# Cross-attention and MoE on eight cores: one load queue, centring ahead of the transpose, two means on GpSimd

## The chip, the cores and the metric

One Trainium2 chip, all 8 cores. Each core runs the same program on its own part of the work; no core waits for another. The metric is the device time in microseconds (us) of the slowest core. Engines: TensorE (PE in the profile; PEld is its weight load), VectorE (DVE), ScalarE (ACT), GpSimd (POOL) and SyncE (SP), which here only issues loads and the store.

## What is computed

A layer norm, cross-attention with 16 heads of 8 columns and a mask, a projection with a residual, a second layer norm, and a gated FFN with 32 experts (the best 8 of the best 2 of 4 groups) and a shared one. Cut to what matters:

```python
def layernorm(x):                      # x: (4, 256, 128)
    return (x - mean(x)) / sqrt(var(x) + 1e-5)
Q, K, V = heads(layernorm(x) @ w_q.T), heads(ctx @ w_k.T), heads(ctx @ w_v.T)
scores = einsum('bhqd,bhkd->bhqk', Q, K) / sqrt(8)
scores = where(mask == 0, -1e9, scores)            # mask: (4, 256, 256), int32
x1 = x + merge(softmax(scores) @ V) @ w_o.T + b_o
h = layernorm(x1)
w = top8_of_top2_groups(sigmoid(h @ gate_w.T) + gate_bias)
out = x1 + sum_e w[e] * mlp_e(h) + shared_mlp(h)
```

## The kernel before

**Work of a core.** A core takes 128 queries of one batch and all 16 heads, with the 256 keys of that batch. Everything is fp32 with 128 partitions, except the mask bias (bf16). There are no loops over tiles: each engine has its list of instructions in one block, and semaphores order the engines against each other.

**Loads.** SP issues x, `qpack` (the identity of 128x128, four columns `place_rows` that say which partitions belong to which head of a group, and the Q weights), the mask (int32, 128x256), `vpack` (V weights, output weights `wo`, router weights), the rows (output bias and router bias, one row read into 128 partitions), and the FFN weights gate, up, down (1088 KB each). ScalarE issues `kpack` (context transposed and the K weights), on its own queue. The lines are 214 to 221 and 454.

**Head.** VectorE takes the mean and the variance of x (L511 to L513), GpSimd makes `rstd` by a power (L235), VectorE makes `xn = (x - mean) * rstd` (L515) and the bf16 identity (L518). TensorE runs nine matmuls on ones (`keep_awake`, L327, 512 columns), the K product (L332), four more such fillers, the transpose of xn (L336); VectorE copies it scaled (L537); then the Q product (L338). VectorE places it (L522): a row group of 32 partitions holds four heads, and `q_placed` holds Q four times, each time with all but one head's rows zero, so that a matmul over 32 rows gives the scores of one head. GpSimd makes the bias from the mask (L238): -2^100 where the mask is 0.

**Attention.** 8 units of two heads. For each: TensorE puts the bias into PSUM with the identity (`masked`, L262) and adds the scores (`batch_scores`, L275); VectorE takes the row maximum of both heads, negated (`row_max`, L528); ScalarE takes the two exponentials with their sums (L466); TensorE transposes them (L289); VectorE or ScalarE copies them out (L534, L558, L472); TensorE adds up values (L316). VectorE's order is written by hand: row maxima 0 to 3, placing V (L549), then maxima and copies in turn, then at the end two `bn_stats` and two `bn_aggr` for the means of `xb` (x plus output bias) and of `wo` (L578 to L584), the reciprocals of the sums (L563, L564), and the last copies.

**After attention.** `xb` and `wo` are centred by GpSimd (L246, L249) so that TensorE can form the centred and transposed x1 at once (L381, L385) while the variance of x1 is still being made. Then the router and the FFN: up products (L410), gate products (L402), the weighting, the down products (L428).

Of the kernel before, what the change touches and what calls it, by code (L numbers as in the profile page):

```python
# [21 lines left out]
P = 128  # L22
# [29 lines left out]
WARM, FILL_COUNT = 9, 4  # L52


CTX0, WK0, KPACK = 0, S, S + P
ID0, PLACE0, WQ0, QPACK = 0, P, P + GH, P + GH + P
# [8 lines left out]
def build(nc, x, kpack, qpack, vpack, rows, mask, wgT, wuT, wdT, out):  # L65
    with ExitStack() as ctx:
        def sb(name, shape, dt=F32):
            return ctx.enter_context(nc.sbuf_tensor(name, shape, dt))
# [10 lines left out]
        q_in = sb("q_in", [P, QPACK])  # L79
# [21 lines left out]
        xn, xnT, xb = sb("xn", [P, D]), sb("xnT", [P, P]), sb("xb", [P, D])  # L101
# [10 lines left out]
        xb_stats, xb_mean_var, xb_centred = sb("xb_stats", [P, 6]), sb("xb_mean_var", [P, 2]), sb("xb_centred", [P, D])  # L112
        wo_stats, wo_mean_var, wo_centred = sb("wo_stats", [P, 6]), sb("wo_mean_var", [P, 2]), sb("wo_centred", [P, D])
# [22 lines left out]
        d_x, d_k, d_q = sem("loaded_x"), sem("loaded_k"), sem("loaded_q")  # L136
# [3 lines left out]
        pool_set = sem("pool_set")  # L140
        identb_ready, bias_ready, xb_ready = sem("identb_ready"), sem("bias_ready"), sem("xb_ready")
# [3 lines left out]
        xn_ready, xnT_ps, xnT_ready = sem("xn_ready"), sem("xnT_ps"), sem("xnT_ready")  # L145
# [11 lines left out]
        xb_stats_ready, xb_mean_ready, xb_centred_ready = sem("xb_stats_ready"), sem("xb_mean_ready"), sem("xb_centred_ready")  # L157
        wo_stats_ready, wo_mean_ready, wo_centred_ready = sem("wo_stats_ready"), sem("wo_mean_ready"), sem("wo_centred_ready")
# [17 lines left out]
        xnT_place, q_place = t_ps[:, 1, 0:P], t_ps[:, 1, P:2 * P]  # L176
# [50 lines left out]
        def _(pool):  # L227
            nc.gpsimd.memset(minus_half[:, :], -0.5)
            nc.gpsimd.memset(v_wide[:, :, :], 0.0)
# [14 lines left out]

            pool.wait_ge(xb_mean_ready, 1)
            nc.gpsimd.tensor_scalar(xb_centred[:, :], xb[:, :], xb_mean_var[:, 0:1], None,  # L246
                                    ALU.subtract).then_inc(xb_centred_ready, 1)
            pool.wait_ge(wo_mean_ready, 1)
            nc.gpsimd.tensor_scalar(wo_centred[:, :], wo, wo_mean_var[:, 0:1], None,  # L249
# [10 lines left out]
        def _(pe):  # L260
            def mask_bias(place, heads):
                nc.tensor.matmul(place, identb[:, :], bias[:, :].unsqueeze(1).broadcast_to([P, heads, S]),  # L262
                                 start=True, stop=False, skip_group_check=True)

            def batch_scores(b, groups):

                if b:
                    pe.wait_ge(q_placed_ready, 2)
                else:
                    pe.wait_ge(kT_ready, 1)  # L270
                    pe.wait_ge(q_placed_ready, 1)
# [75 lines left out]
            pe.wait_ge(q_placed_ready, UH)  # L347
# [152 lines left out]
        def _(dve):  # L500
# [11 lines left out]
            link(nc.vector.bn_aggr(mean_var[:, :], stats[:, :]))  # L512
            nc.vector.tensor_scalar(vareps[:, :], mean_var[:, 1:2], EPS, None, ALU.add).then_inc(var_ready, 1)  # L513
# [204 lines left out]
```

## Time and profile before

| | us |
|---|---|
| Median of 3 runs (39.19 to 39.42) | 39.33 |
| The profiled execution, its own time | 39.21 |
| Span of its slowest core (core 6) | 37.3 |
| Spans of its cores | 36.2 to 37.3 |
| TensorE busy in that span | 33.2 (89%) |
| VectorE busy | 22.1 (59%) |
| ScalarE busy | 16.1 (43%) |
| GpSimd busy | 6.4 (17%) |

The span runs from the first to the last instruction of a core; the time holds also what lies around it. All times in rows are counted from the start of the core's own span. TensorE's matmuls are pipelined, so its busy time is not its load at full rate. In a row of the timeline, the bracket says how long the engine had been idle and what ended that.

### The profile page before, as it was taken

The page shows a single profiled execution, that of the slowest core. Times are in us where ns is not written, and L with a number is a line of the kernel's source. Part 1 is how long each engine was busy: PE and PEld are TensorE (multiplying, and loading weights), DVE is VectorE, ACT ScalarE, POOL GpSimd, SP SyncE. Part 2 cuts the span into 40 slices and gives each one's busy share as a digit, 9 for nine tenths or more (in the row PEclk, how much of TensorE's full clock was granted, in tenths as well). Part 3 has the DMA queues.
Part 4 walks back from the last instruction along what each step waited for, and adds up shares of the span by engine and source line. Part 5 has one row for each costly group of instructions (what it writes and reads, how often), then busy time and mean ns, then how long its engine had stood idle before and what let it go on. Part 6 is the DMA issues. An engine that isn't in the chain of part 4 may idle for free.

```text
span 37.3 us, 746 instructions; the slowest of 8 cores (36.2 to 37.3 us)
## 1 busy us (share of the span) xinstructions
PE 33.2 (89%) x273; PEld 23.9 (64%) x273; DVE 22.1 (59%) x70; ACT 16.1 (43%) x50; POOL 6.4 (17%) x15
## 2 busy tenths in 40 slices
PE   1999999959999999999999969999999979999500
PEld 1333152244667557896659749999999959999300
DVE  0006230038099999999997352488885789796300
ACT  0780004000019999999990031795406594000000
POOL 4900504700040000000191006000000019100000
PEclk9999999999999999999999999999999999999999
DMA  0087878878979999998620000001000000000011
GB/s 0 13 263 243 69 123 63 57 79 234 301 289 308 364 308 308 308 345 364 261 83 28 0 0 0 0 0 26 0 0 0 0 0 0 0 0 0 0 40 31
DMA packets 1443, 4.21 MB, mean 113 GB/s; under 512 B 160, under 2 KB 1056, under 8 KB 1056
## 3 DMA queue, kind: packets, MB, share of 16 engines
q1 hardware_dynamic: 1296, 3.97, 39.2%
q10 hardware_dynamic: 144, 0.20, 1.6%
q8 instruction: 2, 0.03, 0.3%
q14 instruction: 1, 0.01, 0.1%
HBM read 4.10 MB, written 0.07 MB: 112 GB/s over the span
## 4 chain that ended last, share of the span: by engine, by line
PE 65%; DVE 24%; ACT 2%; issue 2%
PE s_ps L327 14%; DVE minus_top L528 12%; PE o_ps L428 10%; PE s_ps L410 10%; PE t_ps L402 10%; DVE probT L534 6%; PE o_ps L316 4%; PE t_ps L332 3%; PE s_ps L275 3%; PE s_ps L262 2%; ACT gate L497 2%; PE t_ps L338 1%; PE s_ps L378 1%; PE t_ps L393 1%; DVE v_wide L549 1%
## 5 line engine op out<-in xcount | busy, mean ns | idle before, releaser
L466 ACT ACTIVATE prob<-s_ps,minus_top 128x256 f32<-128x256 f32 x14 | 6.5, 506 | 4.7 <-DVE minus_top L528 4.7
L327 PE MATMUL s_ps<-const-bfloat16-1.0 128*32 128x512 bf16 x13 | 5.4, 582 | 0.8 <-PEq L710 0.8
L528 DVE TENSOR_REDUCE minus_top<-s_ps 128x2 f32<-128x512 f32 x7 | 4.4, 681 | 1.2 <-PE s_ps L275 1.2
L402 PE MATMUL t_ps<-x2T,wg_sb 128*128 128x128 f32 x34 | 4.5, 278 | 0.2 <-ACT gate L497 0.2
L402 PEld LDWEIGHTS t_ps<-x2T,wg_sb 128*128 128x128 f32 x34 | 4.1, 192 | 0.4 <-ACT gate L497 0.4
L327 PEld LDWEIGHTS s_ps<-const-bfloat16-1.0 128*32 128x32 bf16 x13 | 1.6, 133 | 3.8 <-issue 3.8
L428 PE MATMUL o_ps<-wd_sb,hid 128*128 128x128 f32 x34 | 4.0, 276 | 0.0
L410 PE MATMUL s_ps<-x1cT,wu_sb 128*128 128x128 f32 x32 | 3.9, 278 | 0.0
L428 PEld LDWEIGHTS o_ps<-wd_sb,hid 128*128 128x128 f32 x34 | 3.9, 192 | 0.0
L497 ACT ACTIVATE gate<-t_ps 128x512 f32<-128x512 f32 (+2 forms) x6 | 2.7, 472 | 2.6 <-PE t_ps L402 2.6
L410 PEld LDWEIGHTS s_ps<-x1cT,wu_sb 128*128 128x128 f32 x32 | 3.7, 192 | 0.0
L275 PE MATMUL s_ps<-kT,q_placed 32*128 32x256 f32 x28 | 3.4, 401 | 0.0
L466 ACT ACTIVATION_READ_ACCUMULATOR prob<-s_ps,minus_top 128x1 f32 x14 | 3.4, 240 | 0.0
L608 DVE TENSOR_TENSOR hid<-gw_sb,s_ps 128x512 f32<-128x512 f32 (+1 forms) x5 | 2.8, 580 | 0.4 <-POOL gw_sb L257 0.3
L275 PEld LDWEIGHTS s_ps<-kT,q_placed 32*128 32x128 f32 x28 | 2.1, 184 | 1.3 <-issue 1.2
L289 PE MATMUL t_ps<-q_in,prob 128*128 128x128 f32 x16 | 2.6, 285 | 0.0
L616 DVE TENSOR_TENSOR gw_sb<-s_ps,gate 128x512 f32<-128x512 f32 (+1 forms) x4 | 2.2, 554 | 0.6 <-ACT gate L497 0.6
L257 POOL TENSOR_TENSOR gw_sb<-gate,up_sb 128x512 f32<-128x512 f32 x1 | 1.3, 1276 | 7.4 <-ACT gate L497 7.4
L289 PE MATMUL s_ps<-q_in,prob 128*128 128x128 f32 x16 | 2.4, 280 | 0.0
L289 PEld LDWEIGHTS t_ps<-q_in,prob 128*128 128x128 f32 x16 | 1.7, 140 | 1.0 <-DVE v_wide L549 0.4
L316 PE MATMUL o_ps<-probT,v_wide 128*32 128x128 f32 x64 | 2.3, 277 | 0.0
L262 PE MATMUL s_ps<-bias,identb 128*128 128x512 bf16 x7 | 2.2, 379 | 0.0
(106 smaller groups left out, 44.2 us busy)
## 6 DMA issues: line engine op xcount, KB each, us to landing
wg_sb<-in_wgT SPq DMA_DIRECT2D x1, 1088.0 KB, 11.5
wu_sb<-in_wuT SPq DMA_DIRECT2D x1, 1088.0 KB, 14.4
wd_sb<-in_wdT SPq DMA_DIRECT2D x1, 1088.0 KB, 16.5
k_in<-in_kpack ACTq DMA_DIRECT2D x1, 192.0 KB, 2.7
v_in<-in_vpack SPq DMA_DIRECT2D x1, 144.0 KB, 5.1
q_in<-in_qpack SPq DMA_DIRECT2D x1, 130.0 KB, 2.6
mask_sb<-in_mask SPq DMA_DIRECT2D x1, 128.0 KB, 4.5
row_sb<-in_rows SPq DMA_DIRECT2D x1, 80.0 KB, 7.9
```

The costliest lines, as they stand in the source:

```text
L262: nc.tensor.matmul(place, identb[:, :], bias[:, :].unsqueeze(1).broadcast_to([P, heads, S]), start=True, stop=False, skip_group_check=True)
L275: last = nc.tensor.matmul(s_place(BATCH * b + j, i), q_placed[rows_of, UH * b + i, :], kT[rows_of, :], start=False, stop=True, skip_group_ ...
L289: last = nc.tensor.transpose(t_place(u, i)[:, c, :], prob[:, u, i, c * P:(c + 1) * P], ident)
L316: last = nc.tensor.matmul(o_ps[ROWS * r:ROWS * (r + 1), 0:P], v_wide[:, c, slot * P + ROWS * r:slot * P + ROWS * (r + 1)], probT[:, u, c, ...
L327: nc.tensor.matmul(bank[0:ROWS, :], ones[:, 0:ROWS], ones, start=True, stop=True, skip_group_check=True)
L402: last = nc.tensor.matmul(g_place(k)[:, i * P:(i + 1) * P], wg_sb[:, (first + i) * P:(first + i + 1) * P], x2T[:, :], start=True, stop=True)
L410: last = nc.tensor.matmul(u_place(k)[:, i * P:(i + 1) * P], wu_sb[:, (first + i) * P:(first + i + 1) * P], (x1cT if k else x2T)[:, :], sta ...
L428: last = nc.tensor.matmul(o_ps[:, 0:D], hid[:, k, i * P:(i + 1) * P], wd_sb[:, first + i, :], start=(k == 0), stop=(k == NFG - 1 and i == ...
L466: nc.scalar.activation(prob[:, u, i, :], s_place(u, i), ACT.Exp, bias=minus_top[:, h:h + 1], accum_out=z[:, r, slot:slot + 1]).then_inc(p_ ...
L497: nc.scalar.activation(gate[:, k, 0:count * P], g_place(k), ACT.Silu).then_inc(gate_ready, 1)
L528: nc.vector.tensor_reduce(minus_top[:, UH * u:UH * (u + 1)], s_bank(u).rearrange("q (i k) -> q i k", k=S), AX.X, ALU.max, negate=True).the ...
L608: nc.vector.tensor_tensor(hid[:, k, 0:count * P].rearrange("f (i t) -> f i t", t=P), gw_sb[:, k, 0:count * P].rearrange("f (i t) -> f i t" ...
```

## The change

1. The K pack moves from ScalarE's queue to SP's, behind x, and takes in the Q weights and `place_rows`; `qpack` is gone. The up weights are issued ahead of the gate weights.
2. The identity is not loaded: GpSimd makes both identities, fp32 and bf16, with `affine_select` from a tile of ones, ahead of its other memsets.
3. VectorE only centres x (`xc`). The raw centred x is transposed and goes through the Q product. `rstd` is transposed too, spread over all columns, and comes in when Q is placed: one `scalar_tensor_tensor` for each of four placements, (Q times place_rows) times rstdT. The factor 1/sqrt(8) is in `place_rows`. ScalarE copies xcT and rstdT out of PSUM.
4. The bias is made by VectorE, between the statistics of x and the placing.
5. TensorE runs 7 warm-up matmuls, not 9, and no fillers. In the first four units the bias of unit 0 comes before the scores, the bias of units 1 to 3 after all the scores (`BIAS_LATER`).
6. The means of `xb` and `wo` are made by GpSimd, by adding halves: 128 columns to 64, 32, and so on to 1, from step 32 on for both at once. VectorE's four instructions for them are gone, and its copy of unit 5 stands ahead of the reciprocals.

```diff
-WARM, FILL_COUNT = 9, 4
+WARM = 7
+BIAS_LATER = (1, 2, 3)
...
             sp.dma_start(x_sb[:, :], x).then_inc(d_x, 16)
-            sp.dma_start(q_in[:, :], qpack).then_inc(d_q, 16)
+            sp.dma_start(k_in[:, :], kpack).then_inc(d_k, 16)
             sp.dma_start(mask_sb[:, :], mask).then_inc(d_mask, 16)
             sp.dma_start(v_in[:, :], vpack).then_inc(d_v, 16)
             sp.dma_start(row_sb[:, :], rows.partition_broadcast(P)).then_inc(d_rows, 16)
+            sp.dma_start(wu_sb[:, :], wuT).then_inc(d_wu, 16)
             sp.dma_start(wg_sb[:, :], wgT).then_inc(d_wg, 16)
-            sp.dma_start(wu_sb[:, :], wuT).then_inc(d_wu, 16)
...
+            nc.gpsimd.memset(all_ones[:, :], 1.0).then_inc(ones_set, 1)
             nc.gpsimd.memset(minus_half[:, :], -0.5)
+            pool.wait_ge(ones_set, 1)
+            nc.gpsimd.affine_select(out=ident, in_=all_ones[:, :], pattern=[[-1, P]], compare_op=ALU.is_equal, fill=0.0,
+                                    base=0, channel_multiplier=1).then_inc(ident_set, 1)
...
-            pool.wait_ge(d_mask, 16)
-            nc.gpsimd.tensor_scalar(bias[:, :], mask_sb[:, :], 0.0, MASKED, ALU.is_equal,
-                                    ALU.mult).then_inc(bias_ready, 1)
+            half = D // 2
+            pool.wait_ge(d_v, 16)
+            nc.gpsimd.tensor_tensor(halves[:, 1, :], wo[:, 0:half], wo[:, half:D], ALU.add).then_inc(halved, 1)
...
+            while half > 1:
+                half //= 2
+                pool.wait_ge(halved, steps)
+                nc.gpsimd.tensor_tensor(halves[:, :, 0:half], halves[:, :, 0:half], halves[:, :, half:2 * half],
+                                        ALU.add).then_inc(halved, 1)
+                steps += 1
...
-                if b:
-                    pe.wait_ge(q_placed_ready, 2)
-                else:
-                    pe.wait_ge(kT_ready, 1)
-                    pe.wait_ge(q_placed_ready, 1)
+                pe.wait_ge(kT_ready, 1)
                 for i in range(UH):
+                    pe.wait_ge(q_placed_ready, UH * b + i + 1)
...
-            for u in range(BATCH):
-                masked(u)
+            masked(0)
             batch_scores(0, range(BATCH))
+            for u in BIAS_LATER:
+                mask_bias(s_bank(u), UH, later=True).then_inc(s_ready[u], 1)
...
+            nc.vector.tensor_scalar(xc[:, :], x_sb[:, :], mean_var[:, 0:1], None, ALU.subtract).then_inc(xc_ready, 1)
             nc.vector.tensor_scalar(vareps[:, :], mean_var[:, 1:2], EPS, None, ALU.add).then_inc(var_ready, 1)
...
+            dve.wait_ge(d_mask, 16)
+            nc.vector.tensor_scalar(bias[:, :], mask_sb[:, :], 0.0, MASKED, ALU.is_equal, ALU.mult).then_inc(bias_ready, 1)
+
+            def place_queries(t):
+                nc.vector.scalar_tensor_tensor(out=q_placed[:, t, :], in0=q_place, scalar=place_rows[:, t:t + 1], in1=rstdT[:, :],
+                                               op0=ALU.mult, op1=ALU.mult).then_inc(q_placed_ready, 1)
```

TensorE's head, from the warm-up to the V product. In a row: line, operation, out<-in and the shape. `t_ps`, `s_ps` and `o_ps` are PSUM, `k_in` and `q_in` the loaded packs. Before:

```order
L327 MATMUL s_ps<-const-bfloat16-1.0 32x512 x9
L332 MATMUL t_ps<-k_in 128x256
L327 MATMUL s_ps<-const-bfloat16-1.0 32x512 x4
L336 MATMUL t_ps<-q_in,xn 128x128
L338 MATMUL t_ps<-xnT,q_in 128x128
L262 MATMUL s_ps<-bias,identb 128x512 x4
L275 MATMUL s_ps<-kT,q_placed 128x256 x8
L349 MATMUL t_ps<-v_in,k_in 128x128 x2
```

and in the changed kernel:

```order
L342 MATMUL s_ps<-const-bfloat16-1.0 32x512 x7
L348 MATMUL t_ps<-ident,xc 128x128
L350 MATMUL t_ps<-k_in 128x256
L352 MATMUL o_ps<-ident,rstd 128x128
L354 MATMUL t_ps<-xcT,k_in 128x128
L279 MATMUL s_ps<-bias,identb 128x512
L289 MATMUL s_ps<-kT,q_placed 128x256 x8
L279 MATMUL s_ps<-bias,identb 128x512 x3
L365 MATMUL t_ps<-v_in,k_in 128x128 x2
```

Four fillers are gone, two transposes (centred x, rstd) stand where one was, the first of them ahead of the K product, and three of four biases stand behind the scores.

VectorE's head, from the statistics of x to placing V. Before:

```order
L511 BN_STATS stats<-x_sb 128x6
L512 BN_AGGR mean_var<-stats 128x2
L513 TENSOR_SCALAR vareps<-mean_var 128x1
L515 TENSOR_SCALAR xn<-x_sb,mean_var,rstd 128x128
L518 CAST identb<-q_in 128x128
L537 TENSOR_SCALAR xnT<-t_ps 128x128
L522 TENSOR_TENSOR q_placed<-t_ps,q_in 128x256 x2
L528 TENSOR_REDUCE minus_top<-s_ps 128x2 x4
L549 COPY v_wide<-t_ps 128x4x4x8 x2
```

and in the changed kernel:

```order
L530 BN_STATS stats<-x_sb 128x6
L531 BN_AGGR mean_var<-stats 128x2
L532 TENSOR_SCALAR xc<-x_sb,mean_var 128x128
L533 TENSOR_SCALAR vareps<-mean_var 128x1
L535 TENSOR_SCALAR bias<-mask_sb 128x256
L538 SCALAR_TENSOR_TENSOR q_placed<-t_ps,k_in,rstdT 128x128 x4
L543 TENSOR_REDUCE minus_top<-s_ps 128x2 x4
L563 COPY v_wide<-t_ps 128x4x4x8 x2
```

The bias stands between the statistics and the placements; the copy out of the transpose and the cast of the identity have left VectorE.

## Rows read from the trace of the kernel before

**Rows 1.** The cores: span and mean granted TensorE clock.
```profile
core 3: 37.1 us, clock 1.000
...
core 6: 37.3 us, clock 1.000
core 7: 36.2 us, clock 1.000
```

**Rows 2.** The chain of waits, core 6: start us, length us, engine, output, line.
```profile
5.92 1.31 PE s_ps L327 x4
...
17.38 0.20 DVE xb_stats L578
...
18.45 0.07 DVE wo_mean_var L584
```

**Rows 3.** Timeline of core 6: start us, length us, engine, line, operation.
```profile
6.15 1.09 POOL L238 TENSOR_SCALAR bias<-mask_sb 128x256 bf16<-128x256 int32 x1 [1.72 <-DMA mask_sb<-in_mask]
...
10.31 1.88 DVE L528 TENSOR_REDUCE minus_top<-s_ps 128x2 f32<-128x512 f32 x3 [1.16 <-PE s_ps L275]
```

**Rows 4.** Timeline of core 3, its head.
```profile
3.86 0.29 DVE L511 BATCH_NORM_STATS2 stats<-x_sb 128x6 f32<-128x128 f32 x1 [3.86 <-DMA x_sb<-in_x]
...
4.52 0.70 PE L332 MATMUL t_ps<-k_in 128*128 128x256 f32 x2
...
6.75 1.09 POOL L238 TENSOR_SCALAR bias<-mask_sb 128x256 bf16<-128x256 int32 x1 [1.49 <-DMA mask_sb<-in_mask]
6.83 0.49 PE L338 MATMUL t_ps<-xnT,q_in 128*128 128x128 f32 x2 [0.38 <-DVE xnT L537]
...
7.98 1.02 PE L262 MATMUL s_ps<-bias,identb 128*128 128x512 bf16 x4 [0.67 <-POOL bias L238]
8.94 1.15 PE L275 MATMUL s_ps<-kT,q_placed 32*128 32x256 f32 x16
...
10.10 2.48 DVE L528 TENSOR_REDUCE minus_top<-s_ps 128x2 f32<-128x512 f32 x4 [1.99 <-PE s_ps L275]
```

**Rows 5.** Timeline of core 7, its head.
```profile
3.91 0.29 DVE L511 BATCH_NORM_STATS2 stats<-x_sb 128x6 f32<-128x128 f32 x1 [3.91 <-DMA x_sb<-in_x]
4.24 0.18 DVE L512 BATCH_NORM_AGGREGATE mean_var<-stats 128x2 f32<-128x6 f32 x1
...
9.14 2.48 DVE L528 TENSOR_REDUCE minus_top<-s_ps 128x2 f32<-128x512 f32 x4 [1.16 <-PE s_ps L275]
```

**Rows 6.** Groups by line, core 6: busy us, mean ns of one, idle before.
```profile
L522 DVE TENSOR_TENSOR q_placed<-t_ps,q_in 128x256 f32<-128x256 f32 x2 | 0.8, 420 | 0.6 <-PE t_ps L338 0.6
L515 DVE TENSOR_SCALAR xn<-x_sb,mean_var,rstd 128x128 f32<-128x128 f32 x1 | 0.3, 347 | 0.7 <-POOL rstd L235 0.7
L336 PE MATMUL t_ps<-q_in,xn 128*128 128x128 f32 x1 | 0.3, 328 | 0.0
L592 DVE TENSOR_TENSOR oT<-o_ps,zT 128x128 f32<-128x128 f32 x1 | 0.3, 291 | 0.8 <-PE o_ps L316 0.8
```

**Rows 7.** Stretches, core 6: busy PE, PEld, DVE, ACT, POOL; PEclk, DMA share, GB/s.
```profile
2.80:3.20 0.40, 0.40 (x2) 0.15 (x1) 0.16 (x1) 0.00 (x0) 0.00 (x0) 1.00 0.94 321
8.20:19.00 10.80, 10.73 (x94) 6.91 (x91) 9.41 (x23) 7.96 (x34) 0.91 (x2) 1.00 0.88 296
```

**Rows 8.** The page of core 6: GB/s of its loads in 40 slices of 0.93 us.
```profile
GB/s 0 13 263 243 69 123 63 57 79 234 301 289 308 364 308 308 308 345 364 261 83 28 0 0 0 0 0 26 0 0 0 0 0 0 0 0 0 0 40 31
```

**Rows 9.** Timeline of TensorE, core 6, the centred x and the FFN's start.
```profile
21.19 0.39 PE L381 MATMUL t_ps<-q_in,xb_centred 128*128 128x128 f32 x2
...
22.68 1.14 PE L410 MATMUL s_ps<-x1cT,wu_sb 128*128 128x128 f32 x8
```

**Rows 10.** GpSimd: a group of core 6, and the xb row of core 4's timeline.
```profile
L235 POOL TENSOR_TENSOR rstd<-vareps,minus_half 128x1 f32<-128x1 f32 x1 | 0.5, 548 | 2.1 <-DVE vareps L513 2.1
...
11.45 0.45 POOL L243 TENSOR_TENSOR xb<-x_sb,row_sb 128x128 f32<-128x128 f32 x1 [4.22 <-DMA row_sb<-in_rows]
```

**Rows 11.** One line, core 6, the fillers: ns min/median/max, first and last start.
```profile
L327 PE MATMUL s_ps<-const-bfloat16-1.0 x13: 378/633/635, 0.8 to 6.8; 128*32 128x512 bf16 x13
```

More of the change, by code:

```diff
@@ L62, in head_at, with build @@
     return GH * (u % BATCH) + UH * (u // BATCH) + i
-def build(nc, x, kpack, qpack, vpack, rows, mask, wgT, wuT, wdT, out):
+def build(nc, x, kpack, vpack, rows, mask, wgT, wuT, wdT, out):
     with ExitStack() as ctx:
@@ L227, in _ @@
         def _(pool):
+            nc.gpsimd.memset(all_ones[:, :], 1.0).then_inc(ones_set, 1)
             nc.gpsimd.memset(minus_half[:, :], -0.5)
+            pool.wait_ge(ones_set, 1)
+            nc.gpsimd.affine_select(out=ident, in_=all_ones[:, :], pattern=[[-1, P]], compare_op=ALU.is_equal, fill=0.0,
+                                    base=0, channel_multiplier=1).then_inc(ident_set, 1)
+            nc.gpsimd.affine_select(out=identb[:, :], in_=all_ones[:, :], pattern=[[-1, P]], compare_op=ALU.is_equal, fill=0.0,
+                                    base=0, channel_multiplier=1).then_inc(ident_set, 1)
             nc.gpsimd.memset(v_wide[:, :, :], 0.0)
@@ L243, in _ @@
             nc.gpsimd.tensor_tensor(xb[:, :], x_sb[:, :], bo_rows, ALU.add).then_inc(xb_ready, 1)
-            pool.wait_ge(xb_mean_ready, 1)
-            nc.gpsimd.tensor_scalar(xb_centred[:, :], xb[:, :], xb_mean_var[:, 0:1], None,
+            pool.wait_ge(xb_ready, 1)
+            nc.gpsimd.tensor_tensor(halves[:, 0, :], xb[:, 0:half], xb[:, half:D], ALU.add).then_inc(halved, 1)
+            steps = 2
+            while half > 1:
[4 more added lines that the diff above has]
+                steps += 1
+            pool.wait_ge(halved, steps)
+            nc.gpsimd.tensor_scalar(means[:, :], halves[:, :, 0], 1.0 / D, None, ALU.mult).then_inc(means_ready, 1)
+            pool.wait_ge(means_ready, 1)
+            nc.gpsimd.tensor_scalar(xb_centred[:, :], xb[:, :], means[:, 0:1], None,
                                     ALU.subtract).then_inc(xb_centred_ready, 1)
-            pool.wait_ge(wo_mean_ready, 1)
-            nc.gpsimd.tensor_scalar(wo_centred[:, :], wo, wo_mean_var[:, 0:1], None,
+            nc.gpsimd.tensor_scalar(wo_centred[:, :], wo, means[:, 1:2], None,
                                     ALU.subtract).then_inc(wo_centred_ready, 1)
@@ L260, in _, with mask_bias @@
         def _(pe):
-            def mask_bias(place, heads):
-                nc.tensor.matmul(place, identb[:, :], bias[:, :].unsqueeze(1).broadcast_to([P, heads, S]),
-                                 start=True, stop=False, skip_group_check=True)
+            def mask_bias(place, heads, later=False):
+                return nc.tensor.matmul(place, identb[:, :], bias[:, :].unsqueeze(1).broadcast_to([P, heads, S]),
+                                        start=not later, stop=later, skip_group_check=True)
             def batch_scores(b, groups):
-                if b:
-                    pe.wait_ge(q_placed_ready, 2)
-                else:
-                    pe.wait_ge(kT_ready, 1)
-                    pe.wait_ge(q_placed_ready, 1)
+                pe.wait_ge(kT_ready, 1)
                 for i in range(UH):
+                    pe.wait_ge(q_placed_ready, UH * b + i + 1)
                     for j in groups:
@@ L275, in batch_scores @@
                         last = nc.tensor.matmul(s_place(BATCH * b + j, i), q_placed[rows_of, UH * b + i, :], kT[rows_of, :],
-                                                start=False, stop=True, skip_group_check=True)
-                        if i == UH - 1:
+                                                start=(i == 0 and BATCH * b + j in BIAS_LATER),
+                                                stop=(BATCH * b + j not in BIAS_LATER), skip_group_check=True)
+                        if i == UH - 1 and BATCH * b + j not in BIAS_LATER:
                             last.then_inc(s_ready[j], 1)
@@ L534, in turned_copy @@
                 nc.vector.tensor_copy(probT[:, u, :, :].rearrange("k c q -> k (c q)"), t_bank(u)).then_inc(pT_dve, 1)
-            dve.wait_ge(xnT_ps, 1)
-            nc.vector.tensor_scalar(xnT[:, :], xnT_place, QSCALE, None, ALU.mult).then_inc(xnT_ready, 1)
+            dve.wait_ge(rstdT_ready, 1)
             dve.wait_ge(q_ps, 1)
-            place_queries(0)
-            place_queries(1)
+            for t in range(GH):
+                place_queries(t)
             def place_values():
@@ L705 @@
             "x": a["x"][b, q],
[L706 removed]
+            "kpack": np.concatenate([a["ctx_1024"][b].T, a["L0_xattn_w_k"].T, a["L0_xattn_w_q"].T, places], 1),
             "mask": a["mask_BxSxS2_ik0"][b, q],
@@ L710 @@
     nc = bacc.Bacc("TRN2", target_bir_lowering=False, num_devices=1)
-    names = ("x", "kpack", "qpack", "vpack", "rows", "mask", "wgT", "wuT", "wdT")
+    names = ("x", "kpack", "vpack", "rows", "mask", "wgT", "wuT", "wdT")
     args = [nc.dram_tensor(f"in_{n}", maps[0][f"in_{n}"].shape, mybir.dt.from_np(maps[0][f"in_{n}"].dtype),
```

78 lines of the change are left out of this document (32 added, 46 removed).

## The prediction

> **What bounds the kernel now.** I read the list of cores first [rows 1]: 36.2 to 37.3 us, the slowest is core 6. The profiled execution took 39.21 us, so 1.88 us lie outside core 6's span of 37.33; the median of the three runs is 39.33, 0.12 more. The sum below is made against the 39.21.
>
> Then the chain of waits of core 6 [rows 2]. Its head is TensorE: the warm-up matmuls and the K product, four more fillers of 1.31 us until 7.23, the transpose, the Q product, the mask bias, the scores. Then VectorE's row maxima begin, and from there it goes through attention and the FFN without a DMA in it. So I looked for a fixed point: the first row maximum. It starts at 10.31 on core 6, 10.10 on core 3 and 9.14 on core 7 [rows 3 to 5], and the spans (37.3, 37.1 and 36.2, [rows 1]) end 27.0 us after it on all three. **All that the cores differ by, and all that the head of this change can win, is when the first row maximum starts.**
>
> What sets that start differs. On core 6 it is the fillers: the transpose comes after them, while the bias was made by 7.24, before the Q product had begun [rows 2, 3]. On core 3 it is the mask: GpSimd waited 1.49 us for it, made the bias from 6.75 to 7.84, and TensorE stood idle 0.67 us for it [rows 4]. Mask to first maximum is 10.10 - 6.75 = 3.35 us there. Core 7 got its mask early but x only at 3.91 [rows 5].
>
> **The sum, on core 3, where the mask is latest.**
>
> *Bias from GpSimd (1.09 us, [rows 4]) to VectorE.* No row has VectorE reading int32. Ends: 0.35, its tensor_scalar of half as many elements, and 0.70, twice that [rows 6]. I take 0.42, the row of as many elements (one placement of 128x256, [rows 6]). It stands before the placements in VectorE's own order, so the whole attention head now waits for the mask there.
>
> *Placing Q.* Before, two of 128x256, half of 0.76 each; now four of 128x128 with a PSUM input, each like oT's 0.29 long [rows 6] and so at most 0.29 apart. Only the first is on the path: 0.29. The second is there before TensorE has put out its first four scores. The fourth ends 1.16 after the first began at the latest, while the first maximum comes 0.29 + 1.16 after it; nothing is lost.
>
> *Scores.* TensorE needs the bias, kT and the first placement. From the first score to the first row maximum is 10.10 - 8.94 = 1.16 us [rows 4]. Of the four bias matmuls (the scores start 0.96 after the first of them) three now stand behind the scores, where VectorE is busy with a maximum of some 0.6 for each (three in 1.88, [rows 3]). They leave the path.
>
> Sum: mask 6.75 + 0.42 + 0.29 + 0.05 for the two handovers + 1.16 = 8.67 for the first maximum instead of 10.10: **1.43 us gained**. Core 6 by the same sum starts at 8.07 (2.24 gained), so core 3 becomes the slowest: 8.67 + 27.0 = 35.7, against 37.33 a gain of 1.63.
>
> *Is the rest of the head under that cover?* Core 3: x 3.86, mean 0.51 later, centred 0.35 later, transpose 0.33, then the K product 0.70, the transpose of rstd 0.33, the Q product 0.49 [rows 4, 6]: Q at 6.57; rstd goes after the centring, 0.35 later than now, ready 5.4, turned by TensorE at 5.9, copied by ScalarE at 6.25, kT behind it at 6.6. The bias is ready at 7.17: slack 0.6. Without it (mask early) this chain is next late, see core 7 below.
>
> *GpSimd's new start.* A 128x128 memset, two selects, then the v_wide memset before rstd. No row has affine_select; ends 0.1 and 1.09 each, the bias's [rows 3]. GpSimd waited 2.1 us for rstd's input on core 6 [rows 10], and that input now comes another 0.35 later, behind the centring: room for 2.3 us of selects and memset at the upper end. Nothing on the path.
>
> *The loads.* x, then the K pack with Q's weights and the placing rows (258 KB) on SP's queue; the mask stays third. Ahead of it stood 64 + 130 + 192 = 386 KB over two queues, now 322. In 2.80 to 3.20 the engines were 0.94 busy at 321 GB/s [rows 7], so 64 KB is 0.2 us. Ends: -0.2 if all share the engines; +0.4 if a queue has its own share (128 KB more ahead on SP's). I take -0.2, as the engines were full. On this the Trainium skill, "DMA: Bandwidth & Descriptors", section "Issuing engines are not separate DMA queues", says that all queues interleave on the same 16 engines and a second issuer saves only issue time; by it the end is -0.2, by a reading with separate shares the sum would be 0.6 higher.
>
> *Weights.* Gate and up change places. All loads, the down weights with them, were in by the 22nd slice, 20.5 us [rows 8], and a third of the weights by far earlier. The first are needed at 22.68 [rows 9], 1.6 to 2.2 less now. Nothing.
>
> *The two means.* Four instructions leave VectorE, 0.20 the first and 0.07 the last in the chain, 0.55 together [rows 2]. But ScalarE was busy 7.96 us between 8.20 and 19.00, which is its exponentials without a gap and two copies [rows 7]; the reciprocal needs the last one's sum. The probT copy of unit 5 (0.60) moves ahead of it and fills the gap; zinv is up to 0.1 later, the last copies 0.4 earlier, and TensorE's sum over values waits for both. I book 0, ends +0.1 and -0.2. Without ScalarE's cover the 0.55 would count. GpSimd has instead eight small operations and the two centrings after the rows land, 11.45 at the latest (core 4) [rows 10]. A small one costs between nothing and 0.55 (rstd's power), a centring 0.45 to 0.55 (the xb addition, half the bias): 11.45 + 0.45 + up to 4.4 + between 0.9 and 1.1 = 12.8 to 17.4. The product that takes the centred x came 21.19 - 10.31 = 10.88 us after the first maximum [rows 3, 9], so 18.9 or later now. Hidden by 1.5 at least.
>
> Total: 39.21 - 1.63 - 0.20 = 37.38, and with the 0.12 of the median **37.5 us**.
>
> **Rivals.**
> *The Q chain decides (A).* If the masks land by 6, the cores with a late x set the end. Core 7: 3.91 + 0.51 + 0.35 + 0.33 + 0.70 + 0.33 + 0.49 = Q at 6.62; + 0.29 + 0.05 + 1.16 = 8.12, span 35.1, time 37.0. For: core 7's mask never kept GpSimd waiting. Against: on cores 3 and 6 it landed at 6.75 and 6.15.
>
> *TensorE's clock (B).* Of 13 equal fillers most take 633 ns and the shortest, at the end, 378, though the granted clock reads 1.00 in every stretch [rows 7, 11]. So the first 6 us of core 6 went at the lower level, 1.2 GHz, and the engine rose after 5.8 us of near unbroken matmuls; core 3 rose earlier. The change cuts 13 fillers to 7 and leaves TensorE idle from 6.5 until the bias. If a core is still low then, its scores take 2.3 instead of 1.16 and the biases double: about +1.0, 38.4. Only the slowest core must be hit. The Trainium skill, "TensorE: Matmul & The Clock Gate", section "Part 1: The HAM clock gate", says that the throttled state is the default, activity releases it and the moment varies from run to run; by that rule fewer fillers speak against this change.
>
> *The same, longer: slower than before (C).* If the engine stays low after the first maximum, TensorE, busy 10.73 of the 10.80 us from 8.20 to 19.00 [rows 7], gets half its work done: each us at the low level costs about 0.5. It decides from some 4.5 us of low level, that is until 12.5. To the middle of attention (14) it is +3: 40.5 us. Against: the turns and scores leave no gap, and such work raised it before.
>
> *No gain (D).* Mask on core 3 later by 1.6, from the K pack ahead of it on one queue: 39.2. Against: the engines' fill above.
>
> **How the numbers follow.** The forecast 0.65, A 0.15, B 0.15, C 0.03, D 0.02. The forecast's own bounds: bias -0.2 to +0.3, queue to +0.6, tail -0.2 to +0.1; with A below and B above, 36.7 to 38.4. A measurement of this kernel tells 0.5% (0.2 us) from no change: faster by more 0.95, within it 0.02, slower by more 0.03.
>
> **What would show it.** First row maximum at 8.0 to 8.7 on every core, in the order in which the masks land; bias on VectorE in 0.3 to 0.5 straight after the mask, the first score 0.35 behind; 27.0 us from first maximum to end. Bias long done before the placements: A. 512-column bias matmuls of 630 ns: B or C. xb_centred's end after 19: the means were not hidden. The prediction is wrong if the span from first maximum to end differs from 27.0 by over 0.3, or if the mask lands after 7.3 on some core.

## The result

The changed kernel takes 0.989 of the time of the kernel before (95% interval 0.984 to 0.994): 38.9 us against 39.3, so **0.4 us faster, where 1.8 had been forecast**, and outside the range of 36.7 to 38.4. Its four executions took 38.75 (the profiled one), 38.96, 39.70 and 41.08; this ratio and all below leave out the executions that lie far above the fastest of their kernel, here the last two. The median of all four is 39.33, no better than the 39.30 of before, so the 0.4 us is the gain of the better half. The spread itself matters: before's four executions lay between 39.19 and 39.42.

The list of cores after the change:

```profile
core 0: 36.4 us, clock 1.000
core 1: 37.0 us, clock 0.954
core 2: 34.7 us, clock 1.000
core 3: 36.9 us, clock 1.000
core 4: 35.1 us, clock 1.000
core 5: 36.4 us, clock 0.998
core 6: 34.6 us, clock 1.000
core 7: 36.7 us, clock 0.996
```

Before, all cores lay between 36.2 and 37.3 with a clock of 1.000 on every one of [rows 1]. Now three cores are at or below 35.1, and five are at 36.4 and above. The slowest core sets the time, so two kinds of core are to be told apart. The timeline of core 6, a quick one (start us, length us, engine, line, operation):

```profile
3.90 0.47 PE L348 MATMUL t_ps<-ident,xc 128*128 128x128 f32 x1
4.17 0.75 PE L350 MATMUL t_ps<-k_in 128*128 128x256 f32 x2
...
4.87 0.39 PE L354 MATMUL t_ps<-xcT,k_in 128*128 128x128 f32 x2
...
5.66 0.29 DVE L535 TENSOR_SCALAR bias<-mask_sb 128x256 bf16<-128x256 int32 x1 [1.96 <-DMA mask_sb<-in_mask]
5.87 1.12 DVE L538 SCALAR_TENSOR_TENSOR q_placed<-t_ps,k_in,rstdT 128x128 f32<-128x128 f32 x4
6.01 0.39 PE L279 MATMUL s_ps<-bias,identb 128*128 128x512 bf16 x1 [0.75 <-DVE bias L535]
6.36 1.15 PE L289 MATMUL s_ps<-kT,q_placed 32*128 32x256 f32 x16
...
7.49 2.48 DVE L543 TENSOR_REDUCE minus_top<-s_ps 128x2 f32<-128x512 f32 x4 [0.51 <-PE s_ps L289]
```

This is the head as it was forecast: the K product follows the transpose without a gap, the bias (L535) starts when the mask lands, the scores (L289) take 1.15, and the first row maximum comes at 7.49. The sum of the prediction gives 5.66 + 0.42 + 0.29 + 0.05 + 1.16 = 7.58 for a mask at 5.66. Now core 3, a slow one:

```profile
3.97 0.45 PE L348 MATMUL t_ps<-ident,xc 128*128 128x128 f32 x1
...
5.09 1.22 PE L350 MATMUL t_ps<-k_in 128*128 128x256 f32 x2 [0.67 <-DMA k_in<-in_kpack]
...
6.20 0.29 DVE L535 TENSOR_SCALAR bias<-mask_sb 128x256 bf16<-128x256 int32 x1 [2.31 <-DMA mask_sb<-in_mask]
6.32 0.64 PE L354 MATMUL t_ps<-xcT,k_in 128*128 128x128 f32 x2
...
6.74 0.63 PE L279 MATMUL s_ps<-bias,identb 128*128 128x512 bf16 x1
7.07 1.13 DVE L538 SCALAR_TENSOR_TENSOR q_placed<-t_ps,k_in,rstdT 128x128 f32<-128x128 f32 x4 [0.58 <-PE t_ps L354]
...
7.57 2.09 PE L289 MATMUL s_ps<-kT,q_placed 32*128 32x256 f32 x16 [0.19 <-DVE q_placed L538]
...
9.65 0.69 DVE L543 TENSOR_REDUCE minus_top<-s_ps 128x2 f32<-128x512 f32 x1 [1.45 <-PE s_ps L289]
```

Read the brackets first. TensorE stood idle 0.67 us after the transpose, and what ended that was the landing of the K pack. Then read the lengths against core 6: the K product 1.22 for 0.75, the Q product 0.64 for 0.39, the bias matmul 0.63 for 0.39, sixteen scores 2.09 for 1.15. **The same matmuls take nearly twice as long: TensorE is at 1.2 GHz, the lower of its two levels, until the first row maximum.** That comes at 9.65, not at 8.47 (the forecast's 8.67 less the 0.20 of the loads), and not at the 8.12 that the sum gives for the mask's real landing, 6.20. Of these 1.53 us, 0.61 were lost when the scores started and 0.92 came in the scores.

All cores sort themselves this way. The idle time before the K product was 0 on cores 2 and 6, 0.88 on core 0, 1.26 on 1, 0.67 on 3, 0.87 on 4, 0.58 on 5 and 0.91 on 7. The first maximum came at 7.61 and 7.49 on cores 2 and 6, at 8.03 on core 4 (late K pack, but its matmuls behind the gap ran at the upper level), and at 9.37, 9.03, 9.65, 9.32 and 9.62 on cores 0, 1, 3, 5 and 7. The K product of core 4:

```profile
5.25 0.70 PE L350 MATMUL t_ps<-k_in 128*128 128x256 f32 x2 [0.87 <-DMA k_in<-in_kpack]
```

From the first maximum to the end it was 27.0 to 27.3 us on seven cores. Core 1, the slowest, is the eighth, with 28.0. Its page gives the shares of the chain of waits that ended last, by engine:

```profile
PE 64%; DMA 11%; DVE 11%; ACT 3%; issue 2%; SPq 1%
```

and the same chain in order of time (start us, length us, what) has for its head:

```profile
1.22 4.25 DMA k_in<-in_kpack
...
5.51 0.70 PE t_ps L350 x2
```

The chain of before began with TensorE's warm-up and had no DMA in it [rows 2]. Now 11% of it, 4.25 us, is the K pack on its way. Core 1 in stretches of 2 us (busy time of PE, PEld, DVE, ACT, POOL, then PEclk, DMA share, GB/s):

```profile
4.00:6.00 2.00, 0.73 (x3) 0.49 (x4) 0.00 (x0) 0.28 (x1) 0.23 (x1) 1.00 0.74 125
6.00:8.00 2.00, 1.75 (x14) 1.26 (x16) 1.42 (x5) 0.55 (x2) 0.32 (x1) 0.85 0.87 102
8.00:10.00 2.00, 2.00 (x15) 0.80 (x8) 0.97 (x2) 0.24 (x1) 0.00 (x0) 0.50 1.00 232
10.00:12.00 2.00, 2.00 (x12) 1.45 (x12) 1.95 (x5) 2.00 (x10) 0.58 (x2) 0.80 0.97 284
```

TensorE was busy 0.73 of the 2.00 us from 4.00 to 6.00. Its K product still took 0.70, the upper level, as had the transpose ahead of the gap (0.34, against 0.47 on core 6); then the granted clock fell to 0.50 and came back before 12. So core 1 lost twice: in its scores (1.93 long) and, behind the first maximum, in the first units of attention, which is the extra 1.0 us.

### The profile page after: what moved, and what is told of

It reads as the page before. It is cut to its first block, busy times and chain, and to the rows that moved or that the text cites. A ratio compares the mean times of both kernels' runs of the same rounds, so it can differ in the third digit from the quotient of the medians.

```text
span 37.0 us, 748 instructions; the slowest of 8 cores (34.6 to 37.0 us)
## 1 busy us (share of the span) xinstructions
PE 31.7 (86%) x268; PEld 24.3 (66%) x268; DVE 21.8 (59%) x67; ACT 16.8 (45%) x52; POOL 8.3 (22%) x26
## 4 chain that ended last, share of the span: by engine, by line
PE 64%; DMA 11%; DVE 11%; ACT 3%; issue 2%; SPq 1%
DMA k_in<-in_kpack 11%; PE s_ps L289 11%; PE o_ps L444 10%; PE s_ps L426 10%; PE t_ps L418 10%; PE s_ps L279 6%; DVE probT L549 5%; PE o_ps L331 4%; DVE minus_top L543 3%; PE t_ps L304 3%; PE t_ps L350 2%; PE t_ps L365 2%; ACT gate L516 2%; PE s_ps L394 1%; PE t_ps L409 1%
## 5 line engine op out<-in xcount | busy, mean ns | idle before, releaser
L289 PE MATMUL s_ps<-kT,q_placed 32*128 32x256 f32 x28 | 4.2, 527 | 0.3 <-DVE q_placed L538 0.3
L342 PE MATMUL s_ps<-const-bfloat16-1.0 128*32 128x512 bf16 x7 | 3.1, 624 | 0.8 <-PEq L716 0.8
L289 PEld LDWEIGHTS s_ps<-kT,q_placed 32*128 32x128 f32 x28 | 2.6, 230 | 1.4 <-issue 0.7
L279 PE MATMUL s_ps<-bias,identb 128*128 128x512 bf16 x7 | 3.0, 486 | 0.0
L304 PE MATMUL t_ps<-ident,prob 128*128 128x128 f32 x16 | 2.5, 280 | 0.0
L342 PEld LDWEIGHTS s_ps<-const-bfloat16-1.0 128*32 128x32 bf16 x7 | 0.9, 134 | 2.2 <-issue 2.2
L304 PEld LDWEIGHTS t_ps<-ident,prob 128*128 128x128 f32 x16 | 1.8, 141 | 0.6 <-issue 0.5
L304 PE MATMUL s_ps<-ident,prob 128*128 128x128 f32 x16 | 2.1, 276 | 0.0
```

Source lines behind the costliest of these rows:

```text
L279: return nc.tensor.matmul(place, identb[:, :], bias[:, :].unsqueeze(1).broadcast_to([P, heads, S]), start=not later, stop=later, skip_grou ...
L304: last = nc.tensor.transpose(t_place(u, i)[:, c, :], prob[:, u, i, c * P:(c + 1) * P], ident)
L342: nc.tensor.matmul(bank[0:ROWS, :], ones[:, 0:ROWS], ones, start=True, stop=True, skip_group_check=True)
```

## Experiments

Each kernel was timed in five rounds beside the kernel before; ratios are to that one. From e5 on each edit is put onto e2, the change with fillers, except that e12 is put onto e11.

**e1: the K pack back on ScalarE's queue.**

```diff
-            sp.dma_start(k_in[:, :], kpack).then_inc(d_k, 16)
+            act.dma_start(k_in[:, :], kpack).then_inc(d_k, 16)
```

> The changed kernel, but the K pack is issued by ScalarE on its own queue again. Theory K (the K pack on SP's queue lands up to 1.5 us later than before and so delays the K and Q products): it lands before 4.2 on every core, TensorE does not idle over 0.3 us before the K product, Q is done by 5.9, the first maximum comes at 7.5 to 8.3 on all cores, slowest span 35.2, time 37.2 us. Theory clock (too few matmuls, low level during the scores, whatever the loads do): K pack early, but scores of 1.6 to 2.1 us on some cores, slowest span 36 or more, time 38 us or more. If the queue is not the cause of the late landing: still 5.0 to 5.5 on most cores, time as the changed kernel, 38.8.

Measured: 0.984 (0.978 to 0.989), no different from the change. But the profile, of one of its longer executions (39.72), shows another gap, not none. Core 4:

```profile
5.35 0.45 PE L347 MATMUL t_ps<-ident,xc 128*128 128x128 f32 x1 [1.38 <-DVE xc L532]
...
5.59 1.06 PE L349 MATMUL t_ps<-k_in 128*128 128x256 f32 x2
...
7.92 2.09 PE L288 MATMUL s_ps<-kT,q_placed 32*128 32x256 f32 x16 [0.19 <-DVE q_placed L538]
```

With both loads out at once x landed 2.9 to 3.7 us after its issue, against 1.8 to 2.2 when it went alone ahead of the K pack, and TensorE waited 1.38 for the centred x. After that the scores took 2.09, on five of the eight cores. Cores 2 and 3 had waited longer still (1.49 and 1.48) and had a transpose of 0.30 and scores of 1.15, the upper level: a gap makes the low level likely, and doesn't settle it. The two queues share the same engines, as the Trainium skill says in "DMA: Bandwidth & Descriptors", section "Issuing engines are not separate DMA queues"; the trace agrees with 2.9 to 3.7 against 1.8 to 2.2. So the queue alone is not the cause: a gap of another origin does the same.

**e2: the change, with its fillers put where TensorE waits.** Three more matmuls on ones between the transpose and the K product, one behind the Q product.

```diff
+            keep_awake(3, m_ps)
             pe.wait_ge(d_k, 16)
             nc.tensor.matmul(k_place, wk, ctxT, start=True, stop=True).then_inc(k_ps, 1)
...
             nc.tensor.matmul(q_place, wq, xcT[:, :], start=True, stop=True).then_inc(q_ps, 1)
+            keep_awake(1, m_ps)
```

> The changed kernel with three 512-column fillers between the transpose of x and the K product, and one behind the Q product; loads as in the change. Theory clock: TensorE has no idle time from 0.8 to 6.5 and is at the upper level by the scores on every core; scores take 1.15 us from start to end everywhere, slowest first maximum 8.3, time 37.3 us. Theory K: the K product still starts at 5.1 to 5.5 and the first maximum comes no earlier than 8.0; together with scores still long the time stays near 38.5. If fillers only cost: 39.5 us.

Measured: **0.957 (0.953 to 0.961), 37.7 us**, with spans of 34.9 to 35.9 in the profiled execution. Core 6 there had a late K pack too (4.1 us after issue):

```profile
4.31 1.46 PE L342 MATMUL s_ps<-const-bfloat16-1.0 128*32 128x512 bf16 x3
...
5.70 1.01 PE L351 MATMUL t_ps<-k_in 128*128 128x256 f32 x2
...
7.67 1.15 PE L289 MATMUL s_ps<-kT,q_placed 32*128 32x256 f32 x16
```

The fillers cover the wait, at the lower level themselves (three in 1.46), the clock rises within the K product (1.01, between 0.70 and 1.22), and the scores take 1.15. They did on all eight cores of this execution. First maxima 7.82 to 8.84, ends 27.0 to 27.2 later. This one edit is worth 3.2% (0.957 against 0.989), about 1.2 us, and leads to within 0.2 us of the forecast's 37.5. It isn't a complete cure: one of its six executions took 39.42, with a single core at 37.7 and the others at 35.1 to 36.1.

**e3: the K pack on ScalarE's queue, and three fillers behind the Q product.**

```diff
+            act.dma_start(k_in[:, :], kpack).then_inc(d_k, 16)
...
             nc.tensor.matmul(q_place, wq, xcT[:, :], start=True, stop=True).then_inc(q_ps, 1)
+            keep_awake(3, m_ps)
```

> The changed kernel with the K pack on ScalarE's queue and three fillers behind the Q product, where TensorE waits for the mask. Both theories together: no idle time until the scores, scores of 1.15 us on every core, first maximum = mask + 1.9 us at most, slowest span 35.1, time 37.0 us. Theory K alone: same as the K pack on ScalarE's queue without fillers, or 0.3 us slower by the fillers.

Measured: 0.9995 (0.997 to 1.003): the same three matmuls at the wrong place give nothing back and cost. The gap lay ahead of the transpose (1.20 on core 0), the engine was low behind it, and the three fillers took 1.46 with the bias matmul queued behind them until 8.43. On cores 5 and 7 the level had risen by the scores (1.15), but the first maxima came at 9.69 and 9.72, where e1 had 9.45 and 9.93.

**e4: the kernel before, with the change's number of fillers** and nothing else of it.

```diff
-WARM, FILL_COUNT = 9, 4
+WARM, FILL_COUNT = 7, 0
```

> The kernel before with 7 warm-up matmuls and no fillers after the K product, nothing else. Theory clock: with 13 cut to 7 some cores are at the low level during the biases and scores (379 ns biases become 630 ns), their scores take 2 us and more, and the slowest core gets 0.5 to 1 us slower: 39.9 us. Rival (the fillers were mere delay on core 6 and the clock rises anyway): the transpose starts 1 us earlier, the mask's bias bounds all cores, 38.9 to 39.2 us.

Measured: 1.031 (1.025 to 1.036). In its two shortest executions (40.62 and 40.67) three and four cores have a mean granted clock of 0.954 to 0.956, with spans of 37.5 to 38.6, where before had none [rows 1], and others are as long (up to 38.7) at 1.000. Taking six of thirteen matmuls out of a kernel, with all else as it was, makes it 1.2 us slower. In the profiled execution (41.44) the scores took 1.86 to 2.09 on all eight cores, where before had 1.15. Core 1:

```profile
9.10 2.09 PE L275 MATMUL s_ps<-kT,q_placed 32*128 32x256 f32 x16
```

The 1.2 us are the same size as e2's recovery, from the other side, though six matmuls went here and four came back there.

**e5: e2, with the two means back on VectorE** (as in the kernel before, with the copy of unit 5 behind the reciprocals again).

```diff
-            nc.gpsimd.tensor_tensor(halves[:, 1, :], wo[:, 0:half], wo[:, half:D], ALU.add).then_inc(halved, 1)
-            nc.gpsimd.tensor_tensor(halves[:, 0, :], xb[:, 0:half], xb[:, half:D], ALU.add).then_inc(halved, 1)
...
-            nc.gpsimd.tensor_scalar(means[:, :], halves[:, :, 0], 1.0 / D, None, ALU.mult).then_inc(means_ready, 1)
...
+            nc.vector.bn_stats(xb_stats[:, :], xb[:, :]).then_inc(xb_stats_ready, 1)
+            nc.vector.bn_stats(wo_stats[:, :], wo).then_inc(wo_stats_ready, 1)
...
+            nc.vector.bn_aggr(xb_mean_var[:, :], xb_stats[:, :]).then_inc(xb_mean_ready, 1)
+            nc.vector.bn_aggr(wo_mean_var[:, :], wo_stats[:, :]).then_inc(wo_mean_ready, 1)
```

> The changed kernel with the four fillers (three ahead of the K product, one behind Q) and the two means back on VectorE, in the order of before. Theory (ScalarE's exponentials cover VectorE there): the same as the kernel with the four fillers, 37.7 us, within 0.15; 27.0 us from first maximum to end. Rival (VectorE sets the end of attention): 0.4 to 0.5 us slower, 38.2 us.

Measured: 0.961 (0.957 to 0.965), no different from e2. The means are worth nothing either way.

**e6: e2, with all four biases ahead of the scores**, as before.

```diff
-BIAS_LATER = (1, 2, 3)
+BIAS_LATER = ()
```

> The changed kernel with the four fillers, and the biases of units 0 to 3 all ahead of the scores, as before the change. Theory: three matmuls of 0.21 us at the upper level go ahead of the first score where TensorE waits for the first placement 0.35 us after the bias; 0.3 us slower, 38.0 us. If TensorE were at the low level they would cost 1.3 less that wait: 38.7 us.

Measured: 0.973 (0.969 to 0.978), 0.6 us slower than e2. Core 0, at the upper level throughout:

```profile
6.17 1.13 DVE L541 SCALAR_TENSOR_TENSOR q_placed<-t_ps,k_in,rstdT 128x128 f32<-128x128 f32 x4
6.30 1.04 PE L279 MATMUL s_ps<-bias,identb 128*128 128x512 bf16 x4
...
7.27 1.15 PE L289 MATMUL s_ps<-kT,q_placed 32*128 32x256 f32 x16
```

Four biases take 1.04 and the first score stands right behind them, 1.10 after the placing began; in e2 it is 0.50. All 0.6 of it is on the path: the placing hides nothing of it. The profiled execution took 40.07 by core 4 alone, 38.3 long against 35.4 to 36.6; what held that core up is shown under e9.

**e7: e2, with the bias on GpSimd**, as before.

```diff
-            nc.vector.tensor_scalar(bias[:, :], mask_sb[:, :], 0.0, MASKED, ALU.is_equal, ALU.mult).then_inc(bias_ready, 1)
+            nc.gpsimd.tensor_scalar(bias[:, :], mask_sb[:, :], 0.0, MASKED, ALU.is_equal, ALU.mult).then_inc(bias_ready, 1)
```

> The changed kernel with the four fillers and the bias back on GpSimd, behind rstd. Theory: bias 1.09 us after the mask instead of 0.29, while the placements no longer wait for it; mask at 5.7 to 6.4, bias matmul at 6.9 to 7.6 against 6.3 to 7.3 in the kernel with the four fillers: 0.3 us slower, 38.0 us. If the Q chain sets the first score on the slowest cores: no difference, 37.7 us.

Measured: 0.968 (0.964 to 0.971), 0.4 us slower than e2. Core 3:

```profile
6.31 1.10 POOL L247 TENSOR_SCALAR bias<-mask_sb 128x256 bf16<-128x256 int32 x1 [2.12 <-DMA mask_sb<-in_mask]
...
7.46 0.39 PE L283 MATMUL s_ps<-bias,identb 128*128 128x512 bf16 x1 [0.46 <-DVE q_placed L542]
```

The bias takes 1.10 instead of 0.29, and the first score follows it at 7.78.

**e8: two fillers ahead of the K product instead of e2's three.**

```diff
-            keep_awake(3, m_ps)
+            keep_awake(2, m_ps)
             pe.wait_ge(d_k, 16)
```

> The changed kernel with two fillers ahead of the K product and one behind Q. Theory clock: one filler less (0.43 us at the low level) brings the K product forward on cores whose K pack has landed by then, but leaves up to 0.4 us more idle on the others; if the level still rises in time everywhere 37.5 us, if not on some core 38.3 us or more.

Measured: 0.952 (0.947 to 0.957), the best ratio, though its interval and e2's overlap; the fastest execution took 37.24. But its eight executions reach up to 39.42 with a median of 37.73, and in the profiled one (39.06) a single core is at 37.3 with the others at 34.7 to 35.8. That core's K product:

```profile
5.96 1.22 PE L351 MATMUL t_ps<-k_in 128*128 128x256 f32 x2 [0.62 <-DMA k_in<-in_kpack]
```

Two fillers leave a gap again when the K pack is late enough, and that core falls back into the changed kernel's pattern. Core 7 had the same gap (0.63) and a K product of 0.70, so here too the gap alone doesn't settle it.

**e9: e2, with the rows' load (one row read into 128 partitions) behind the up weights.**

```diff
-            sp.dma_start(row_sb[:, :], rows.partition_broadcast(P)).then_inc(d_rows, 16)
             sp.dma_start(wu_sb[:, :], wuT).then_inc(d_wu, 16)
+            sp.dma_start(row_sb[:, :], rows.partition_broadcast(P)).then_inc(d_rows, 16)
```

> The changed kernel with the four fillers and the load of the rows (one row of 640 bytes read into 128 partitions) issued behind the up weights. If the rows' load is what holds up the K pack and the mask on most cores, the K pack lands by 4.2 on all cores, the mask by 5.5, slowest first maximum 8.0, 37.2 us. If it is not, K 4.0 to 5.9 and mask 5.7 to 6.4 as in the kernel with the four fillers, 37.7 us. The rows then land at 12 to 14, the centred x by 17: no cost at the end in either case.

Measured: 0.967 (0.964 to 0.969). The K pack landed 3.0 to 4.8 us after its issue, no earlier than in the change (2.7 to 4.2): the rows' load isn't what delays it. The kernel is also 0.4 us slower than e2, with intervals that don't overlap; neither expectation had that, and its cause is not shown. The profiled execution took 39.48, by one core, 37.8 long against 35.0 to 36.0. Core 6:

```profile
4.27 0.45 PE L348 MATMUL t_ps<-ident,xc 128*128 128x128 f32 x1 [0.29 <-DVE xc L534]
...
6.04 1.22 PE L351 MATMUL t_ps<-k_in 128*128 128x256 f32 x2
```

Here x was late (3.29), the gap of 0.29 lay ahead of the transpose, and with all fillers in place and no gap behind it the core stayed at the lower level into its scores (1.75). The long core of e6 (core 4) has the same gap, 0.25, and the same K product, 1.22. So e2's fillers cover a wait for the K pack and not one for x; whether the long core of e2's own execution of 39.42 was such a one, no trace shows.

**e10: e2, with the K pack ahead of x.**

```diff
+            sp.dma_start(k_in[:, :], kpack).then_inc(d_k, 16)
             sp.dma_start(x_sb[:, :], x).then_inc(d_x, 16)
-            sp.dma_start(k_in[:, :], kpack).then_inc(d_k, 16)
```

> The changed kernel with the four fillers and the K pack issued ahead of x. If the late landing belongs to what is second on the queue, K lands by 3.7 and x at 3.5 to 4.5; x then starts the transpose up to 1.5 us later, and the slowest first maximum is 9.3, 38.3 us. If it belongs to the time (about 3 to 4.4 us after the start, whatever is under way), K lands by 3.5, before it, and x is hit on most cores, with the same result of 38.3 us or worse. No gain by either.

Measured: 1.017 (1.014 to 1.020), 39.9 us, a miss of mine by 1.6 us. The K pack now landed 2.6 to 3.3 us after its issue, but x 2.4 to 3.1 after, and TensorE does the transpose first. Core 4:

```profile
5.18 0.45 PE L348 MATMUL t_ps<-ident,xc 128*128 128x128 f32 x1 [1.21 <-DVE xc L534]
...
5.55 1.46 PE L342 MATMUL s_ps<-const-bfloat16-1.0 128*32 128x512 bf16 x3
...
6.95 1.22 PE L351 MATMUL t_ps<-k_in 128*128 128x256 f32 x2
```

The gap of 1.21 lies ahead of the fillers, which can't fill it; they only push the K product, whose operands were there, to 6.95.

**e11: e2, with the K pack as two loads**, context and K weights first, then Q weights and `place_rows`.

```diff
-            sp.dma_start(k_in[:, :], kpack).then_inc(d_k, 16)
+            sp.dma_start(k_in[:, 0:WQ0], kpack[:, 0:WQ0]).then_inc(d_k, 16)
+            sp.dma_start(k_in[:, WQ0:KPACK], kpack[:, WQ0:KPACK]).then_inc(d_q, 16)
```

> The changed kernel with the four fillers and the K pack in two loads: context and K weights (192 KB), then Q weights and the placing rows (66 KB). Theory of a hold-up at a fixed time: the first part is in before it on more cores (landing by 4.1), the K product starts with the last filler at 5.0 to 5.7; Q waits for the second part, which lands at 5 to 5.7 as the pack did: 37.5 to 37.7 us. If landing only follows the bytes ahead: K 0.2 us earlier, mask 0.4 later by the extra issue, 38.0 us.

Measured: 0.960 (0.957 to 0.963), as e2.

**e12: e11 with two fillers instead of three.**

```diff
-            keep_awake(3, m_ps)
+            keep_awake(2, m_ps)
```

> The changed kernel with the K pack in two loads and two fillers ahead of the K product instead of three. Theory clock with an early first part: it lands between 3.9 and 5.0, so two fillers (4.4 to 5.3) bridge the wait on nearly all cores, TensorE does not idle over 0.3 us, scores 1.15 us on every core, slowest span 35.6: 37.3 us. If less filler work lets the level stay low on some core: 37.8 us or more.

Measured: 0.956 (0.951 to 0.962), but with a median of 38.92 over its eight executions (37.52 to 39.21). The expected 37.3 was missed: nothing is won over e2, and it varies as e8 does. In the profiled execution (38.88) one core is at 37.2: core 0, with a gap of 0.35 ahead of the transpose and a K product of 1.22.

## Why the prediction was wrong

**The fixed point held.** First row maximum to end, forecast as 27.0: 27.0 to 27.3 on seven cores. By its own bound (0.3) the prediction was wrong on core 1, 28.0, whose clock was 0.50 behind that point. It is the one core on which something behind the head decided.

**Bias, placing, biases later: right in sign and roughly in size.** For the move of the bias the sum had 1.09 - 0.42, less the 0.29 of the placement that now stands behind it, so 0.38; e7 measures 0.4. It let the 0.96 from the first bias matmul to the scores leave the path; e6 measures 0.6 for three of the four. On core 6 the whole sum came out 0.09 too high, partly by luck: the placing began 0.21 after the bias had (forecast 0.42), and the scores 0.49 after the placing (forecast 0.29 + 0.05).

**Mask: the latest landing was 0.3 better than forecast.** Forecast 0.2 earlier, it landed at 5.66 on core 6 and 6.20 on core 3, where it had been 6.15 and 6.75 [rows 3, 4]: 0.5 to 0.55 earlier. It wasn't earlier everywhere: on core 0 it went from 5.38 to 6.09, and from issue to landing on core 7 from 3.5 to 4.4. The landings drew together.

**GpSimd: right.** Groups by line on core 3 and the row of its timeline in which `xb` is centred:

```profile
L258 POOL TENSOR_TENSOR halves<-halves 128x64 f32<-128x64 f32 (+5 forms) x6 | 1.4, 232 | 0.5
...
L264 POOL TENSOR_SCALAR xb_centred<-xb,means 128x128 f32<-128x128 f32 x1 | 0.6, 608 | 0.1
...
L234 POOL TENSOR_SCALAR_AFFINE_SELECT ident<-all_ones 128x128 f32<-128x128 f32 x1 | 0.3, 292 | 0.0
...
11.62 0.61 POOL L264 TENSOR_SCALAR xb_centred<-xb,means 128x128 f32<-128x128 f32 x1
```

The selects took 0.29 each, inside the ends of 0.1 and 1.09; the additions 0.23 on average, below the 0.55; a centring took 0.61, a little above its 0.45 to 0.55. `xb` was centred by 12.23, long before 18.9. e5 confirms the 0 for the means.

**The step that failed is "Is the rest of the head under that cover?"** It set K at x's landing + 0.51 + 0.35 + 0.33, "then the K product 0.70", and so took for granted that the K pack was there and that TensorE was at the upper level. Before, the K pack landed on ScalarE's queue 2.5 to 3.4 us after its issue, its product was done at 5.22 on core 3 [rows 4], thirteen fillers stood around it [rows 11], and the scores took 1.15 on every core. Even so the upper level wasn't there for the K product on every core. Core 6 of before:

```profile
4.69 1.22 PE L332 MATMUL t_ps<-k_in 128*128 128x256 f32 x2
```

The 0.70 was core 3's. The part on the loads weighed what stood ahead of the mask, and never the landing of the K pack itself, although it was the load that had moved. It landed at 5.1 to 5.5 on five of eight cores (5.0 on core 5), second on the queue. That alone cost little. On core 3 the K product started at 5.09, where the chain had it at 5.05, as x was there 0.86 earlier; and core 4, with its pack at 5.25 and the upper level behind it, had its first maximum at 8.03, inside the forecast. What it did was to leave TensorE idle for 0.6 to 1.3 us at a point where the change had also taken the fillers away. What failed are the lengths: 0.70 and 0.49 for the products and 1.16 for the scores are those of the upper level, and core 3 took 1.22, 0.64 and 2.09.

**So the outcome is rival B**, which had 0.15 and a price of about 1.0: "If a core is still low then, its scores take 2.3 instead of 1.16". They took 2.09 on core 3, and B's mark, a 512-column bias matmul of 630 ns, stands in its row at 0.63. Where B was short: it saw the engine idle from 6.5 until the bias, and missed the gap at 4.4 to 5.5. It was given 0.15 although one slow core is enough for it ("Only the slowest core must be hit"), and it hit five of eight. Its time, 38.4, was also 0.5 too low. The Trainium skill, "TensorE: Matmul & The Clock Gate", section "Part 1: The HAM clock gate", has the low level as the default state and activity as what ends it; the traces agree on cores 0, 3, 5 and 7, with 1.22 for the K product behind a gap, and on core 6, with 0.75 without one; on core 4 it took 0.70 behind a gap of 0.87. Measured both ways, the fillers' removal costs 1.2 us (e2 in the changed kernel, e4 in the one before), two thirds of the 1.8 forecast as gain. That e2 ends near 37.5 doesn't make the forecast right: it is another kernel, whose slowest first maximum (8.84) is later than the 8.47 of the sum. C, the low level carried on into attention, was seen in part on core 1, at 1.0 and not 3.

**What stays open.** Why the K pack, second on the queue, lands 2.7 us after its issue on one core and 4.2 on the next. It isn't the rows' load (e9), and cutting it in two doesn't cure it (e11). It also isn't settled why core 4 came out of its gap (0.87) at the upper level and cores 0 and 3 (0.88 and 0.67) at the lower: the transpose ahead of the gap was at the lower level on all three (0.47, 0.47 and 0.45).

## What to carry to other kernels

A load that moves to another queue has a landing of its own: follow the first instruction that needs it before counting what stands ahead of others. Matmuls that compute nothing are part of the head's timing; before cutting them, look for every gap that TensorE will have, and keep fillers directly ahead of the wait that can grow late (e2), since behind it (e3) or behind another gap (e10) they cost and win nothing in the time. They make the low level rarer and don't rule it out (e2, e9). And read all eight cores: cores 2 and 6 alone would have shown the change as a success of over 2 us.

## What was not expected of the hardware

- The granted clock reads 1.00 in the head of core 3 (mean 1.000 over its span) while its matmuls last 1.22, 0.64 and 2.09 instead of 0.70, 0.39 and 1.15. The column shows a fall after a rise (0.50 on core 1), not the low level from the start; the lengths of equal matmuls show it.
- A fall, once it came, lasted: core 1 had 0.50 for all of 8.00 to 10.00 with TensorE busy 2.00 of 2.00.
- x landed 1.8 to 2.2 us after issue at the head of the only queue, 2.9 to 3.7 with the K pack on a second queue (e1), and 2.4 to 3.1 behind it on the same one (e10).
- VectorE makes bf16 from 256 columns of int32 in 0.29 us, GpSimd in 1.09 [rows 4]; a 128x128 `affine_select` took 0.29.
